# One-head attention: targets spread by TensorE and compared in PSUM, and the last chain behind its sums

### What is the reference?

```python
x = x + L0(h)                    # GCN, relu, then this:
xw = x @ W
e = leaky_relu((xw @ a_src)[src] + (xw @ a_dst)[dst], 0.2)
m = segment_max(e, dst, num_segments=n)
ex = exp(e - m[dst])
s = segment_sum(ex, dst, num_segments=n)
alpha = ex / (s[dst] + 1e-16)
agg = segment_sum(alpha[:, None] * xw[src], dst, num_segments=n)
return relu(agg + b)
```

### What was edited?

In the one-head attention only: the broadcast of `dloc_T` becomes a load to one partition. TensorE spreads a quarter of it at a time (512 edges) over 128 partitions by a matmul with a row of ones, into PSUM bank 3, and VectorE compares that bank and writes a quarter of `onehot_T`; both happen at steps 8, 11 and 14 of one group and step 1 of the next. The sums have three banks in place of four. In the last group but one, the last group's chain is put behind all sixteen sums. The eight-head attention keeps its form.

```diff
--- before.py
+++ after.py
@@ -23,7 +23,9 @@
 ROUND = 2 * GROUP
 STEPS = -(-(E // P + REAL_TILES) // ROUND) * ROUND
 ROUNDS = STEPS // ROUND
-SUM_BANKS = {1: (0, 1, 2, 3), HEADS: (0, 1, 3)}
+SUM_BANKS = {1: (0, 1, 2), HEADS: (0, 1, 3)}
+SPREAD_BANK = 3
+TURNS_OF_GROUP = {1: 4, HEADS: 1}
 RING = 3
 TURNS = ROUNDS // RING
 LEFT = ROUNDS - RING * TURNS
@@ -163,6 +165,7 @@
         iota_row = sb("iota_row", [P, P])
         iota_bf = sb("iota_bf", [P, P], BF16)
         iota_col = sb("iota_col", [P, 1])
+        ones_bf = sb("ones_bf", [1, P], BF16)
         eps_col = sb("eps_col", [P, 1])
         srcI = sb("srcI", [P, STEPS], I32)
         dloc = sb("dloc", [P, STEPS])
@@ -353,6 +356,7 @@
         eight |= {k: STEPS for k in ("mm", "added")}
         eight |= {k: ROUNDS for k in ("as_tr", "linked", "joined", "back", "turned", "small", "old", "rho", "rho_mm", "rescale",
                                       "own_col", "ad_sum")}
+        eight["turned"] = TURNS_OF_GROUP[1] * ROUNDS
         eight |= {k: 2 * ROUNDS for k in ("row_tr", "col_tr", "ad_mm", "ex")}
         eight |= {"scan": 4 * ROUNDS, "edge": 48 * ROUNDS, "dloc_in": 16 * ROUNDS, "parts": 1, "primed": 1}
         g4 = Phase("g4", g1, eight)
@@ -553,6 +557,11 @@
                 sp.wait_ge(*ph.at("primed", 1))
                 span = spans[:, 0:2 * 17 * heads].rearrange("p (a h k) -> p a h k", a=2, h=heads)
                 for g in range(ROUNDS):
+                    if heads == 1:
+                        if g > 0:
+                            sp.wait_ge(*ph.at("turned", 4 * g))
+                        sp.dma_start(dloc_T[0:1, :], dloc_rows[g * SG:(g + 1) * SG].rearrange("(o e) -> o e", o=1)
+                                     ).then_inc(ph("dloc_in"), 16)
                     if g > 0:
                         sp.wait_ge(*ph.at("scan", 4 * g))
                     sp.dma_start(reset_T[0:heads * ROUND, :],
@@ -560,10 +569,11 @@
                     for a in range(2):
                         sp.dma_start(span[:, a, :, 1 - a:17 - a], span_rows[a:a + 1, ROUND * g:ROUND * (g + 1)].unsqueeze(1)
                                      .broadcast_to([1, heads, ROUND])).then_inc(ph("edge"), 16)
-                    if g > 0:
-                        sp.wait_ge(*ph.at("turned", g))
-                    sp.dma_start(dloc_T, dloc_rows[g * SG:(g + 1) * SG].rearrange("(o e) -> o e", o=1)
-                                 .broadcast_to([P, SG])).then_inc(ph("dloc_in"), 16)
+                    if heads > 1:
+                        if g > 0:
+                            sp.wait_ge(*ph.at("turned", g))
+                        sp.dma_start(dloc_T, dloc_rows[g * SG:(g + 1) * SG].rearrange("(o e) -> o e", o=1)
+                                     .broadcast_to([P, SG])).then_inc(ph("dloc_in"), 16)
 
 
             with sp.Fori(0, EARLY // 2 - 1) as m:
@@ -691,6 +701,7 @@
                       allow_small_or_imprecise_dtypes=True).then_inc(consts, 1)
             pool.memset(ones[:, :], 1.0).then_inc(consts, 1)
             pool.memset(eps_col[:, :], EPS).then_inc(consts, 1)
+            pool.memset(ones_bf[:, :], 1.0).then_inc(consts, 1)
             pool.memset(b_gat[:, D:D + 1], 0.0).then_inc(consts, 1)
             pool.memset(b_heads[:, D:TW], 0.0).then_inc(consts, 1)
             seq.done(pool.memset(ident[:, :], 0.0))
@@ -1163,7 +1174,7 @@
         @block.tensor
         def _(pe):
 
-            pe.wait_ge(consts, 13)
+            pe.wait_ge(consts, 14)
             pe.wait_ge(spread_in, 1)
             nc.tensor.matmul(banks[0][:, 0:LONGS], ones[0:1, :], lasts_f[:, :], start=True, stop=True).then_inc(spread, 1)
 
@@ -1316,7 +1327,7 @@
 
                 def targets(g, tile_of, half, reused):
 
-                    pe.wait_ge(*ph.at("turned", g + 1))
+                    pe.wait_ge(*ph.at("turned", TURNS_OF_GROUP[heads] * (g + 1)))
                     if reused:
                         pe.wait_ge(*ph.at("ad_sum", g))
                     for k in range(GROUP):
@@ -1325,6 +1336,14 @@
                                                 start=True, stop=True)
                     done.then_inc(ph("ad_mm"), 1)
 
+                def spread_targets(g, q, very_first=False):
+
+                    pe.wait_ge(*ph.at("dloc_in", 16 * (g + 1)))
+                    if not very_first:
+                        pe.wait_ge(*ph.at("turned", 4 * g + q))
+                    nc.tensor.matmul(banks[SPREAD_BANK], ones_bf[:, :], dloc_T[0:1, q * 4 * P:(q + 1) * 4 * P],
+                                     start=True, stop=True).then_inc(ph("spread"), 1)
+
                 def tiles_of(g):
                     return step_values(mybir.EngineType.PE, 0, ROUND * g, ROUND, NT - 1)
 
@@ -1340,12 +1359,18 @@
 
                 pe.wait_ge(*ph.at("parts", 1))
                 sources(0, 0, 0, False)
+                if heads == 1:
+                    for q in range(4):
+                        spread_targets(0, q, q == 0)
                 end_rows(0)
                 tile_of = tiles_of(0)
                 for half in range(2):
                     targets(0, tile_of, half, False)
                 end_cols(0)
                 maxima(0)
+                if heads == 1:
+                    for q in range(3):
+                        spread_targets(1, q)
                 sources(1, 0, 1, True)
 
                 sums = SUM_BANKS[heads]
@@ -1371,7 +1396,7 @@
                         nc.tensor.matmul(banks[sums[(ROUND * b + k) % len(sums)]][:, 0:D + w],
                                          onehot_b[(2 * b + k // GROUP) % RING][:, k % GROUP, :],
                                          G_b[b][:, k, 0:D + w], start=True, stop=True).then_inc(ph("mm"), 1)
-                        if after > 0:
+                        if after > 1 or after == 1 and heads > 1:
                             j = k if after > 1 else k - LAST_AT
                             if j == 0 and after == 1:
                                 sources(g + 1, it + (b + 1) // RING, (b + 1) % RING, True)
@@ -1383,6 +1408,17 @@
                                 end_cols(g + 1)
                             if j == 9:
                                 maxima(g + 1)
+                        if heads == 1 and after > 1 and k in (8, 11, 14):
+                            spread_targets(g + 2, (k - 8) // 3)
+                        if heads == 1 and after > 0 and k == 1:
+                            spread_targets(g + 1, 3)
+                    if after == 1 and heads == 1:
+                        sources(g + 1, it + (b + 1) // RING, (b + 1) % RING, True)
+                        end_rows(g + 1)
+                        for half in range(2):
+                            targets(g + 1, tile_of, half, True)
+                        end_cols(g + 1)
+                        maxima(g + 1)
                     if after > 2:
                         sources(g + 2, it + (b + 2) // RING, (b + 2) % RING, True)
                 turns(pe, group, pe.Fori)
@@ -1587,7 +1623,7 @@
             dve.wait_ge(edges_in, 16 * 6)
             nc.vector.scalar_tensor_tensor(out=code_i, in0=dst_i, scalar=float(CODE), in1=src_i,
                                            op0=ALU.mult, op1=ALU.add).then_inc(codes, 1)
-            dve.wait_ge(consts, 13)
+            dve.wait_ge(consts, 14)
             for a, distance in enumerate((-1.0, float(P - 1))):
                 seq.start(nc.vector.tensor_scalar(up[:, a, :], diff[:, :], distance, None, ALU.is_equal))
 
@@ -1852,15 +1888,18 @@
                     nc.vector.tensor_tensor_scan(fwd[0:n, :], reset_T[0:n, 0:P], banks[4][0:n, 0:P], LOW,
                                                  ALU.add, ALU.max).then_inc(ph("scan"), 1)
 
-                def step_backward(g, reused):
+                def target_onehots(g, q, reused):
+
+                    dve.wait_ge(*ph.at("spread", 4 * g + q + 1))
+                    if reused:
+                        dve.wait_ge(*ph.at("ad_mm", 2 * g))
+                    nc.vector.tensor_scalar(onehot_T[:, q * 4 * P:(q + 1) * 4 * P], banks[SPREAD_BANK], iota_col[:, 0:1], None,
+                                            ALU.is_equal).then_inc(ph("turned"), 1)
+
+                def step_backward():
 
                     nc.vector.tensor_tensor_scan(both[0:n, ::-1], reset_T[0:n, P:0:-1], banks[4][0:n, P - 1::-1], LOW,
                                                  ALU.add, ALU.max).then_inc(ph("scan"), 1)
-                    if heads == 1:
-                        dve.wait_ge(*ph.at("dloc_in", 16 * (g + 1)))
-                        if reused:
-                            dve.wait_ge(*ph.at("ad_mm", 2 * g))
-                        nc.vector.tensor_scalar(onehot_T, dloc_T, iota_col[:, 0:1], None, ALU.is_equal).then_inc(ph("turned"), 1)
 
                 def link_carry():
 
@@ -1989,7 +2028,10 @@
 
                 parts_of_nodes(ph, heads)
                 step_forward(0, False)
-                step_backward(0, False)
+                step_backward()
+                if heads == 1:
```

(23 more changed lines are left out.)

### What does the profiler show before the change?

The page is one execution under the profiler, slowest core; times in us unless marked ns, Lnnn a source line. Parts: engine busy times, 40 slices in busy tenths (PEclk is TensorE's granted clock), DMA queues, the critical chain, the costliest instruction groups (busy, mean ns, idle before and its releaser), DMA issues.

```text
span 3221.2 us, 53736 instructions
## 1 busy us (share of the span) xinstructions
PE 2412.0 (75%) x10312; PEld 1702.2 (53%) x10313; DVE 2190.8 (68%) x6567; ACT 1424.2 (44%) x2912; POOL 2159.4 (67%) x2261
## 2 busy tenths in 40 slices
PE   4799999836556564888888898888888737766775
PEld 3566666524434442566666676666666524444444
DVE  6666666536666667666666645777777638888888
ACT  4222222213333335566666454444444536555552
POOL 4677777457777774777777505777776267777782
PEclk9899999967787876899999999999999968777777
DMA  5555555534444443788888703444445044444451
GB/s 147 184 170 170 169 170 170 129 108 130 129 128 127 126 122 65 248 259 259 266 257 263 178 33 122 130 128 129 129 128 100 27 121 135 136 137 136 136 111 40
DMA packets 241357, 471.46 MB, mean 146 GB/s; under 512 B 51099, under 2 KB 151239, under 8 KB 241212
## 3 DMA queue, kind: packets, MB, share of 16 engines
q0 software_dynamic: 101248, 278.25, 32.6%
q1 hardware_dynamic: 139964, 191.78, 17.8%
HBM read 397.35 MB, written 72.48 MB: 146 GB/s over the span
## 4 chain that ended last, share of the span: by engine, by line
PE 51%; DVE 17%; issue 15%; POOL 6%; DMA 4%; ACT 4%; DVEq 3%; SPq 0%; ACTq 0%; POOLq 0%
PE psum L1217 14%; PE psum L1371 12%; PE psum L1249 10%; DVE acc L1740 5%; PE psum L1510 3%; POOL G L724 3%; PE psum L1238 2%; POOL HT L724 2%; DVE G L2221 2%; DVE G L2157 1%; POOL Q L724 1%; DVE onehot L2137 1%; DVEq L370 1%; DMA HT<-table_gat,srcI 1%; DVEq L1740 1%
## 5 line engine op out<-in xcount | busy, mean ns | idle before, releaser
L1740 DVE TENSOR_TENSOR acc<-acc,psum 128x256 f32 (+2 forms) x2080 | 875.5, 421 | 390.2 <-PE psum L1217 264.9
L1217 PE MATMUL psum<-G,onehot 128*128 128x256 f32 x2496 | 772.4, 405 | 150.4 <-DVE acc L1740 124.9
L1217 PEld LDWEIGHTS psum<-G,onehot 128*128 128x128 f32 x2496 | 428.6, 191 | 383.2 <-DVE acc L1740 287.2
L724 POOL DMA_INDIRECT G<-table_msg,srcI x416 | 395.6, 951 | 172.1 <-issue 90.8
L724 POOL DMA_INDIRECT G<-table_gate,srcI x416 | 408.1, 981 | 146.5 <-issue 89.6
L724 POOL DMA_INDIRECT G<-table_gcn,srcI x416 | 394.4, 948 | 166.0 <-issue 104.2
L1510 PE MATMUL psum<-Q,H 128*128 x832 | 215.7, 406 | 32.8 <-ACT H L1093 32.6
L940 ACT ACTIVATE HT<-HT 128x512 f32<-128x512 f32 x104 | 65.5, 630 | 369.1 <-DVE HT L1749 369.1
L1113 ACT ACTIVATE G<-G 128x1024 f32<-128x1024 f32 x104 | 109.9, 1057 | 268.4 <-DVE G L2221 268.4
L1249 PE MATMUL psum<-w_gate,HT 128*128 128x256 f32 x832 | 218.3, 385 | 0.0
L1371 PE MATMUL psum<-G,onehot 128*128 128x258 f32 (+1 forms) x576 | 214.3, 516 | 4.2 <-DVE G L1972 1.8
(11 more groups left out here) (333 smaller groups left out, 4945.6 us busy)
## 6 DMA issues: line engine op xcount, KB each, us to landing
H<-gate_rows SPq DMA_DIRECT2D x416, 128.0 KB
gate_rows<-HT SPq DMA_DIRECT2D x52, 512.0 KB, 3.4
HT<-dloc_rows SPq DMA_DIRECT2D x52, 512.0 KB, 4.0
gate_rows<-Q SPq DMA_DIRECT2D x46, 512.0 KB, 3.6
H<-dloc_rows SPq DMA_DIRECT2D x26, 512.0 KB, 4.2
HT<-in_edge_attr SPq DMA_DIRECT2D x52, 128.0 KB
G<-table_gcn,srcI POOLq DMA_INDIRECT x416
G<-table_gate,srcI POOLq DMA_INDIRECT x416
```

What stands on the lines that cost most here:

```text
L724: pool.indirect_dma_start(out=places[b][:, k, 0:width], out_offset=None, in_=table, in_offset=bass.IndirectOffsetOnAxis(ap=srcI[:, step:st ...
L1217: nc.tensor.matmul(banks[4 + k % 2][:, 0:D], onehot[:, k, :], G[:, k, 0:D], start=True, stop=True).then_inc(ph("mm"), 1)
L1740: nc.vector.tensor_tensor(acc[:, bass.ds(reg, 1), 0:width], acc[:, bass.ds(reg, 1), 0:width], banks[sums_in[k % len(sums_in)]][:, 0:width] ...
```

### How fast was the old version?

| | before |
|---|---|
| time, median of 3 runs (lowest to highest) | 3221.19 us (3217.64 to 3224.58) |
| the profiled execution: its time / its span | 3222.98 us / 3221.2 us |
| busy, share of the span: PE / DVE / ACT / POOL | 75% / 68% / 44% / 67% |
| one-head attention, gathers issued | 675 to 1217 us of the span |
| in 800 to 880 us: PE / DVE / ACT / POOL busy | 50.66 / 54.37 / 24.49 / 61.41 us of 80 |
| in 800 to 880 us: DMA share, bytes moved | 0.46, 128 GB/s |

### What was expected?

The prediction took GpSimd's gathers to bound the one-head attention, at 20.0 us a group plus any stretch. From 3221 us it took 17 us for unstretched gathers and 5 us for the last chain, giving 3199 us, range 3191 to 3210 us.

### What happened to the run time?

Change in run time: -0.55%.

The changed kernel takes 3205.49 us (median of 6 runs, 3203.28 to 3211.57); beside it the kernel before took 3224.04 us (6 runs). The ratio is 0.9945, with a 95% interval of 0.9933 to 0.9956, so about 18 us or 0.55% came off. The span of the profiled execution is 3205.3 us after 3221.2 us.

What follows compares the result with a forecast made beforehand.

Steps and rivals of the forecast that it cites:

- GpSimd sets the pace, VectorE does not: One-head attention: gathers 0.30 us apart, a group of 16 takes 20.0 us; VectorE idles 5.79 us before a group's first operation.
- One comparison stretches one gather in each group by 0.65 to 0.7 us, 17 us in all: One-head attention: the 2,048-wide bf16 comparison stretches the gather starting beside it; removing it gives back 17 us over 25 or 26 groups.
- The new comparisons in PSUM stretch nothing: One-head attention: fp32 comparisons from PSUM, four of 512 elements, at most 692 ns each, leave gathers at plain length.
- VectorE gains up to 3.1 us a group and has room for it: One-head attention: VectorE gains about 2.1 us a group, perhaps 1 us more from waits, fitting in 5.79 us of idle time.
- Moving the last chain gives 5 us: End of one-head attention: sums move into 6.02 us of idle time, the chain shrinks from 12.0 to about 6.5 us, saving 5 us.
- The way to a slower kernel: One-head attention: PSUM comparisons hold GpSimd too, 1.8 us more a group, giving 3263 us; chance of slower by over 0.2%: 0.07.

### Why was the prediction nearly right, and where it was wrong?

The main cause of the measured 18 us is that GpSimd's gathers are no longer held up by VectorE's comparison in SBUF. The kernel took 3205.49 us after 3224.04 us; the 416 gathers together took 23.4 us more than 0.945 us each before and 4.3 us more after. The last one started 541.4 us after the first in the kernel before and 522.4 us after it in the changed one, 19.0 us sooner.

**GpSimd sets the pace, VectorE does not.** Right. GpSimd waits 0.30 us between gathers in both kernels, and each microsecond that a gather lost or regained moved the last gather by as much (19.1 and 19.0 us).

**One comparison stretches one gather in each group by 0.65 to 0.7 us, 17 us in all.** Right, in kind and in size: 25 gathers beside the 25 comparisons lost 17.7 us together, 0.71 us each. That 19 us came back is in part luck: 2.3 us of it is a single gather of 3.29 us beside another row of comparisons at the start, which stretched no gather beyond 1.06 us in any of the seven other traces. With the old broadcast load kept beside the new comparison the kernel took 3207.0 us and the excess was 4.7 us, so it is the comparison and not the 13 MB of transfers.

**The new comparisons in PSUM stretch nothing.** Right, but for a small rest: with 104 of them, of 0.73 us each, one gather in 416 is over 1.2 us, and the 127 gathers that overlap them lost 1.6 us in all. Comparing the same pieces from SBUF, at the same places, cost 3.2 us of excess (the excess is the time of all 416 gathers above 0.945 us each). What the prediction did not see is that reading from PSUM is the smaller part. Setting quarters apart already takes away 15.5 of 19 us (excess 7.9 us from SBUF, 23.4 before; 2.3 us of both sums are that single gather); four quarters in a row take away nothing (25.1 us). The Trainium skill says on its page "SBUF — State Buffer", section "Who interferes with whom", that VectorE and GpSimd share one pair of ports, and that a one-source VectorE operation in a two-port mode blocks a GpSimd operation for the whole instruction. The 0.71 us lost beside an operation of 0.72 us agrees with that rule; the 0.12 us a group that four separate quarters of 0.34 us cost is much less than a loss of each one's length.

**VectorE gains up to 3.1 us a group and has room for it.** Right, with a smaller number: 15.05 us from a group's first operation to the weights of the next group became 16.95 us, and 5.8 us of waiting became 3.0 us.

**Moving the last chain gives 5 us.** This is the step that failed. It took the 6.02 us of idle time before the last chain as room for the sums that moved, and carried it over into the changed kernel. There the room is gone. The sums of the last group but one begin 2.3 us after the last gather, where they began with it, because VectorE needs 1.9 us more a group and the gathers have run ahead (with the pieces compared from SBUF VectorE took 16.1 us a group, and the sums began 0.8 us after the last gather); and they take 13.5 us. With the chain put back between the sums the last rows had landed 8.3 us after the last gather and the chain started at 8.7 us; behind the sums it starts at 15.85 us. The chain alone did shrink, from 12.0 to 6.7 us, but that only made up for the late start: from the last gather to the last sum it is 35.3 us after 34.2. With the chain put back the kernel took 3201.4 us, and the phase, from the first gather to the first operation behind the last sum, 555.3 us; it was 558.2 us in the whole change and 556.7 us in the kernel with the load kept, which has the moved chain too. By these traces, one of each kernel, moving the chain costs 1.4 to 2.9 us; the times don't show it, as the intervals of the ratios overlap (0.9908 to 0.9947 with the chain put back, 0.9933 to 0.9956 in the whole change). On the kernel before, without the new comparisons, the same move took 4.5 us off the end and the ratio was 0.9975. So the saving was real in the kernel that the prediction read, and the other half of the change used it up. The slower sums go with a lower TensorE clock: 0.51 in the first 5 us of them in the changed kernel, 1.00 where the chain was moved alone. These are the windows of the two, in that order (busy us of each engine, granted clock, DMA share, GB/s):

```profile
1195.00:1200.00 5.00, 4.91 (x11) 3.28 (x12) 3.15 (x12) 5.00 (x13) 0.00 (x0) 0.51 0.86 86
1200.00:1205.00 5.00, 4.67 (x16) 2.94 (x14) 3.87 (x13) 0.56 (x2) 0.00 (x0) 0.81 0.19 21
```

```profile
1210.00:1215.00 5.00, 4.41 (x17) 2.92 (x18) 3.97 (x16) 4.97 (x14) 2.36 (x3) 1.00 1.04 149
1215.00:1220.00 5.00, 5.00 (x17) 2.30 (x17) 4.88 (x17) 1.68 (x5) 0.00 (x0) 1.00 1.04 79
```

0.51 is close to the lower of the two levels, 1.2 GHz, and 1.00 is the upper, 2.4 GHz. At the lower one additions followed each other in 0.86 us, each waiting for TensorE, and at the upper in 0.64 us. Three banks for the sums in place of four do not explain the 0.86 us: the changed kernel with the broadcast load kept has three as well, its sums of that group ran at a granted clock of 1.00, additions followed each other in 0.64 us, and the sixteen took 11.7 us in place of 13.5. Nor does the clock explain why the move brought nothing: at 1.00 the chain still started 14.7 us after the last gather, against 10.4 in the kernel before, and the last sum came 33.6 us after it, against 34.2 before and 32.0 with the chain put back. Whether three banks cost anything elsewhere no run shows.

**The way to a slower kernel** was that comparisons in PSUM hold GpSimd as well. Nothing of it appeared. A wide operation that does hold GpSimd costs what it says, though: with the comparison written with two tensors in SBUF (2.25 us) the kernel took 3273 us, 1.0122 of the kernel before.

The forecast sum of 3199 us was 6 us low. By the traces 5 us of the chain not gained and 1.1 us lost at the end, less 2 us that the gathers gave beyond the forecast, make 4 us of that, and the kernel before ran 3 us slower in the comparison than in the runs that the forecast started from.

### What carries over to other kernels?

Where GpSimd issues the gathers and sets the pace, look for gathers above the usual length and for the VectorE operation that starts beside them; what counted here is how long VectorE ran without a gap on a bf16 comparison with its source, or both its tensors, in SBUF, not how busy it was. Move such an operation to a PSUM source, or cut it and set the pieces apart, even if VectorE works longer for it, as long as VectorE has idle time. Two changes that draw on the same idle time must be costed together: here one of them was worth 4.5 us alone and nothing beside the other, where by single traces it cost 1.4 to 2.9 us.

### What did the runs show of the hardware that was not expected?

An elementwise VectorE operation with both tensors in SBUF held an indirect gather of GpSimd for its whole length: beside an operation of 2.25 us 25 gathers lost 2.28 us each. The Trainium skill, page "SBUF — State Buffer", section "Who interferes with whom", says that such an operation contends with GpSimd's reads, and infers that writing the descriptors is not touched by it. This gather reads its row numbers from SBUF, so the loss agrees with the first; which of its accesses waits no run here shows, and so the second stays untested.

Four short fast operations of 0.34 us that stand apart in a group cost 0.12 us together; four in a row, 1.11 us, stretched one gather in each group, by 0.90 us on average. The traces show what goes with the difference. With pieces of 512 compared from SBUF, 32 gathers began from 0.10 us before to 0.19 us after a piece, and 20 of them lost more than 0.05 us, up to 0.28; 45 began 0.11 to 0.70 us before one, and none of them did; 12 began 0.72 to 0.78 us before one, and 4 of them did. At the first of these distances from a comparison in PSUM 24 gathers of the changed kernel lost 0.02 us at most. It looks as if a gather needs what VectorE holds only at two moments, about 0.1 and about 0.75 us after its start: a piece of 0.34 us can fall between them, and 0.72 or 1.11 us without a gap cannot. That is read from the distances in these traces, and no run tested it.

It does not cover everything. Sixteen fp32 one-hot comparisons run in a row at the start of the phase, 3.2 us without a gap. One gather of the kernel before, begun 0.04 us after the row began, took 3.29 us; with only the last chain moved, a gather begun 0.02 us after the row began took 0.95 us, and none of the other traces has one beyond 1.06 us there. Why stays open.

A comparison of 512 elements took 0.73 us from PSUM in fp32 and 0.34 us from SBUF in bf16. The Trainium skill, page "VectorE: DVE Perf Modes", section "Why PSUM operands drop a tier", gives the reason that PSUM has one read port for VectorE and fp32 from it runs at the plain rate; the trace agrees on the order of the two.
